# A decoder kernel: V projections one place later in the local attention, and the second cross attention's norm, maxima and pieces in another order

**Profile.** The page is one execution under the profiler, slowest core; times in us unless marked ns, Lnnn a source line. Parts: engine busy times, 40 slices in busy tenths (PEclk is TensorE's granted clock), DMA queues, the critical chain, the costliest instruction groups (busy, mean ns, idle before and its releaser), DMA issues.

```text
span 1686.8 us, 37575 instructions
## 1 busy us (share of the span) xinstructions
PE 1540.9 (91%) x15357; PEld 802.9 (48%) x15357; DVE 1166.2 (69%) x2022; ACT 925.2 (55%) x1626; POOL 623.9 (37%) x578
## 2 busy tenths in 40 slices
PE   7887668999999999889999999999999999999996
PEld 2544434455545554333645445463545545364553
DVE  5786485666667665347777777687778767778873
ACT  2435332444453444435667767666676766676673
POOL 5462000010010000105565655556565655556461
PEclk9999678999999999979999999999999999999998
DMA  7134200000000000203132322314142331324120
GB/s 248 39 123 171 77 8 1 7 22 1 22 22 1 22 1 1 96 1 127 35 123 87 101 106 68 134 40 135 51 136 86 89 130 32 132 68 136 70 67 13
DMA packets 52393, 119.38 MB, mean 71 GB/s; under 512 B 15488, under 2 KB 20352, under 8 KB 50816
## 3 DMA queue, kind: packets, MB, share of 16 engines
q1 hardware_dynamic: 52224, 116.99, 21.2%
HBM read 37.52 MB, written 0.52 MB: 23 GB/s over the span
## 4 chain that ended last, share of the span: by engine, by line
PE 70%; DVE 13%; ACT 8%; issue 4%; POOL 3%; DMA 1%; SPq 0%; DVEq 0%; ACTq 0%; POOLq 0%
PE ps L426 6%; PE ps L436 5%; PE ps L292 4%; PE ps L284 4%; PE ps L390 4%; PE ps L274 4%; PE ps L407 3%; PE ps L1674 3%; PE ps L1678 2%; PE ps L1620 2%; PE ps L1640 2%; PE ps L337 2%; PE ps L2138 2%; PE ps L2140 2%; PE ps L2146 2%
## 5 line engine op out<-in xcount | busy, mean ns | idle before, releaser
L724 POOL TENSOR_TENSOR big<-big 128x512 f32<-128x512 f32 x112 | 144.6, 1291 | 276.1 <-DMA big<-big 275.3
L733 POOL TENSOR_TENSOR big<-big,nm 128x384 f32<-128x384 f32 x224 | 185.0, 847 | 163.4 <-DVE nm L666 163.4
L624 DVE TENSOR_TENSOR big<-ps,big 128x512 f32<-128x512 f32 x224 | 153.7, 686 | 59.7 <-ACT sq L502 40.6
L2033 POOL TENSOR_TENSOR big<-big 128x512 f32<-128x512 f32 x24 | 31.2, 1321 | 415.7 <-ACT big L1808 415.7
L557 ACT ACTIVATE big<-big 128x384 f32<-128x384 f32 x224 | 109.4, 522 | 95.0 <-DVE big L676 94.1
L1947 DVE TENSOR_TENSOR big<-ps,fix 128x512 f32<-128x512 f32 x192 | 119.1, 683 | 55.1 <-PE ps L1620 54.7
L625 DVE TENSOR_TENSOR big<-ps,big 128x512 f32<-128x512 f32 x224 | 152.5, 681 | 0.0
L426 PEld LDWEIGHTS ps<-big 128*64 128x64 f32 x3584 | 120.5, 144 | 53.3 <-ACT big L569 32.1
L426 PE MATMUL ps<-big 128*64 128x64 f32 x3584 | 135.3, 231 | 11.6 <-ACT big L569 11.6
L725 POOL TENSOR_TENSOR big<-big 128x512 f32<-128x512 f32 x112 | 145.3, 1297 | 0.0
L673 DVE TENSOR_REDUCE nm<-ps 128x4 f32<-128x384 f32 x224 | 113.3, 547 | 36.3 <-PE ps L390 33.8
(11 more groups left out here) (304 smaller groups left out, 2847.9 us busy)
## 6 DMA issues: line engine op xcount, KB each, us to landing
big<-big SPq DMA_DIRECT2D x224, 256.0 KB, 2.4
big<-big SPq DMA_DIRECT2D x112, 128.0 KB, 2.4
big<-in_F_w SPq DMA_DIRECT2D x18, 512.0 KB, 3.7
big<-in_zero SPq DMA_DIRECT2D x8, 1088.0 KB, 12.6
big<-big SPq DMA_DIRECT2D x84, 64.0 KB, 2.0
big<-in_D_w SPq DMA_DIRECT2D x12, 256.0 KB, 3.1
big<-in_F_wo SPq DMA_DIRECT2D x6, 512.0 KB, 4.0
big<-in_F_w SPq DMA_DIRECT2D x6, 341.0 KB, 3.9
```

Of the source, the lines that this page charges most:

```text
L624: dve.tensor_tensor(tmp[:, i, w, :], ps[:, k, :], tb[:, 2 * w, :], ALU.mult).then_inc(*part.mark((key, b, p, 0)))
L724: pool.tensor_tensor(Q[:, p, :], tmp[:, i, 0, :], swp[:, i, 0:T], ALU.add).then_inc(*roped.mark((key, b, p)))
L733: pool.tensor_tensor(v, v, nm[:, p % 3, 16 + 4 * h:20 + 4 * h].unsqueeze(2).to_broadcast([128, 4, KW]), ALU.mult)\
```

**Old kernel.**

| | before |
|---|---|
| median of 3 runs (lowest, highest) | 1686.0 us (1683.37, 1690.14) |
| the profiled execution's own time, its span | 1688.78 us, 1686.8 us |
| TensorE busy in the span | 1540.9 us (91%) |
| VectorE, ScalarE, GpSimd busy | 1166.2 us (69%), 925.2 us (55%), 623.9 us (37%) |
| mean granted clock of TensorE | 0.948 |

**Task.**

```python
x = x + L0_attn(layernorm(x)); x = x + L0_xattn(layernorm(x), ctx); x = x + L0_ffn(layernorm(x))
x = x + L1_attn(layernorm(x))                      # stage D, 6 layers of linear attention
x = x + L1_xattn(layernorm(x), ctx)                # stage E
x = x + L1_ffn(layernorm(x))                       # stage F, below

def L1_xattn(q, kv):                               # 154 context tokens
    scores = einsum('bhqd,bhkd->bhqk', heads(q @ Wq.T + bq), heads(kv @ Wk.T + bk)) / sqrt(8)
    out = einsum('bhqk,bhkd->bhqd', softmax(scores), heads(kv @ Wv.T + bv))
    return merge(out) @ Wo.T + bo

def L1_ffn(x):
    for i in range(6):
        q, k, v = split(shift_tokens(x) @ Wqkv[i], 3)
        q, k = l2norm(q) * qs, l2norm(k) * ks      # then rotary tables with scales
        sim = einsum(q, k of the window) * 8       # 32 tokens back
        x = softmax(mask(sim)) @ v @ Wo[i] + x
        x = ffn(shift_tokens(x)) + x               # layernorm, gated GELU
    return x
```

**Patch.** In stage F the V projections 3, 4 and 5 each stand one slot later on TensorE and ScalarE, 6 and 7 follow, and 7 stands in step 1. In stage E the first sequence's score blocks 0 and 1 stand ahead of the other sequence's mean and variance matmuls, with ScalarE's square and root moved to match; the second sequence's maxima are taken in 8 groups of four banks instead of 16 of two, with the output projection and its sum behind them; the bank of that projection is 3 instead of 5. In the tail of stage D the first sequence's maxima are issued by twos.

```diff
@@ -313,18 +313,18 @@
                 if p in hooks:
                     hooks[p]()
             if l2:
-                a_v_pe(pe, key, b, 3)
                 if "up" in hooks:
                     hooks["up"]()
                 a_ss_pe(pe, key, b, NP // 2 - 1)
-                a_v_pe(pe, key, b, 4)
+                a_v_pe(pe, key, b, 3)
                 if "down" in hooks:
                     hooks["down"]()
                 a_spread_q_pe(pe, key, b, 0)
                 a_spread_k_pe(pe, key, b, 0)
+                a_v_pe(pe, key, b, 4)
             else:
                 a_v_pe(pe, key, b, 4)
-            a_v_pe(pe, key, b, 5)
+                a_v_pe(pe, key, b, 5)
 
         def a_ss_pe(pe, key, b, g):
 
@@ -446,11 +446,13 @@
                 if l2 and p == 0:
                     a_spread_k_pe(pe, key, b, 1)
                 if p == 0:
-                    a_v_pe(pe, key, b, 2 * NT - 2)
+                    a_v_pe(pe, key, b, 5 if l2 else 6)
                 if l2 and p + 2 < NP:
                     a_spread_k_pe(pe, key, b, p + 2)
                 if p == 0:
-                    a_v_pe(pe, key, b, 2 * NT - 1)
+                    a_v_pe(pe, key, b, 6 if l2 else 7)
+                if l2 and p == 1:
+                    a_v_pe(pe, key, b, 7)
                 if p in late:
                     late[p]()
                 if p >= 2:
@@ -521,7 +523,6 @@
                 if p in hooks:
                     hooks[p]()
             if l2:
-                a_v_act(act, key, b, 3)
                 if "up" in hooks:
                     hooks["up"]()
                 act.wait_ge(*full[5].at((key, b, "ss", NP // 2 - 1)))
@@ -531,9 +532,9 @@
                 act.activation(rn, rn, ACT.Exp, scale=-0.5, bias=eps5[:, 3:4]).then_inc(*n_ready.mark((key, b)))
                 act.wait_ge(*n_ready.at((key, b)))
                 act.activation(high, rn, ACT.Copy).then_inc(*high_out.mark((key, b)))
+                a_v_act(act, key, b, 3)
+                a_mid_act(act, key, b)
                 a_v_act(act, key, b, 4)
-                a_mid_act(act, key, b)
-                a_v_act(act, key, b, 5)
             else:
                 a_v_act(act, key, b, 4)
                 a_v_act(act, key, b, 5)
@@ -575,9 +576,11 @@
                 if l2 and p == 0:
                     a_k_norm_act(act, key, b, 1)
                 if p < 2:
-                    a_v_act(act, key, b, NT + 2 + p)
+                    a_v_act(act, key, b, (5 if l2 else 6) + p)
                 if l2 and p + 2 < NP:
                     a_k_norm_act(act, key, b, p + 2)
+                if l2 and p == 1:
+                    a_v_act(act, key, b, 7)
                 a_exp_act(act, key, b, p, l2)
                 if p >= 2:
                     a_merge_act(act, key, b, p - 2)
@@ -1280,7 +1283,7 @@
             dve.sem_inc(o_ready, 1)
 
 
-        E_OUT = (5, 5)
+        E_OUT = (3, 5)
 
         def e_max_pe(pe, b, u):
             t, j, hf = u // 4, u // 2 % 2, u % 2
@@ -1297,6 +1300,22 @@
                                  KB[b][rows, 2 * j:2 * j + 2, :].rearrange("p a b -> p (a b)"),
                                  start=True, stop=True, tile_position=(32 * r, 0))
             last.then_inc(*full[2 * hf + 1].mark(("E", b, "u", u)))
+
+        def e_max4_pe(pe, g):
+            t, j = g // 2, g % 2
+            if g == 0:
+                pe.wait_ge(*q_ready.at(("E", 1)))
+                pe.wait_ge(*kb_ready.at(1))
+            if g < 2:
+                take(pe, *range(4 * j, 4 * j + 4))
+            else:
+                pe.wait_ge(*e_max.at((1, 2 * (g - 2) + 1)))
+            for r in range(4):
+                rows = slice(32 * r, 32 * r + 32)
+                last = pe.matmul(ps[:, 4 * j + r, 0:2 * S], qtE[1][rows, 128 * t:128 * t + 128],
+                                 KB[1][rows, 2 * j:2 * j + 2, :].rearrange("p a b -> p (a b)"),
+                                 start=True, stop=True, tile_position=(32 * r, 0))
+            last.then_inc(*full[4 * j + 3].mark(("E", 1, "g", g)))
 
         def e_turn_pe(pe, b):
             for t in range(NT):
@@ -1357,10 +1376,10 @@
 
         def e_pe(pe):
             e_turn_pe(pe, 0)
+            e_score_pe(pe, 0, 0)
             norm_mean_pe(pe, "E1", 1, 6, x[:, cols(1)], (x_new.at(("D", 1)),))
-            e_score_pe(pe, 0, 0)
+            e_score_pe(pe, 0, 1)
             norm_var_pe(pe, "E1", 1, 7)
-            e_score_pe(pe, 0, 1)
             e_out_pe(pe, 0, 0)
             e_score_pe(pe, 0, 2)
             e_out_pe(pe, 0, 1)
@@ -1371,10 +1390,9 @@
             e_score_pe(pe, 0, 4)
             e_out_pe(pe, 0, 3)
             e_out_pe(pe, 0, 4)
-            for u in range(4 * NT):
-                if u == 8:
-                    e_y_pe(pe, 0)
-                e_max_pe(pe, 1, u)
+            for g in range(2 * NT):
+                e_max4_pe(pe, g)
+            e_y_pe(pe, 0)
             e_turn_pe(pe, 1)
             norm_mean_pe(pe, "F0", 0, 6, x[:, cols(0)], (x_new.at(("E", 0)),))
             e_score_pe(pe, 1, 0)
@@ -1393,9 +1411,7 @@
                 act.wait_ge(*full[0].at(("E", b, "max")))
                 act.activation(mT, ps[:, 0, :], ACT.Copy, scale=-1.0).then_inc(*e_neg.mark(b))
                 read(act, 0, e_neg, b)
-                if b == 0:
-                    norm_sq_act(act, "E1", 1, 6)
-                else:
+                if b == 1:
                     norm_sq_act(act, "F0", 0, 6)
                 for i in range(5):
                     if i >= 2:
@@ -1407,11 +1423,12 @@
                         act.wait_ge(*full[k].at(("E", b, "s", i, c_)))
                         act.activation(PT_[:, 4 * (i % 2) + c_, :], ps[:, k, :], ACT.Exp, scale=DS ** -0.5).then_inc(*e_exp.mark((b, i, c_)))
                         read(act, k, e_exp, (b, i, c_))
-                    if i == 0:
-                        if b == 0:
-                            norm_root_act(act, "E1", 1, 7, 0)
-                        else:
-                            norm_root_act(act, "F0", 0, 7, 0)
+                    if b == 0 and i == 0:
+                        norm_sq_act(act, "E1", 1, 6)
+                    if b == 0 and i == 1:
+                        norm_root_act(act, "E1", 1, 7, 0)
+                    if b == 1 and i == 0:
+                        norm_root_act(act, "F0", 0, 7, 0)
                     if (b, i) == (0, 2):
                         e_k_act(act, 1)
                         e_q_act(act, 1)
@@ -1437,6 +1454,15 @@
                 for r in (2 * hf, 2 * hf + 1):
                     read(dve, r, e_max, (b, u))
 
+        def e_max4_dve(dve, g):
+            t, j = g // 2, g % 2
+            dve.wait_ge(*full[4 * j + 3].at(("E", 1, "g", g)))
+            dve.tensor_reduce(mx[:, t, :].rearrange("p (r i) -> p r i", r=4)[:, :, 2 * j:2 * j + 2],
+                              ps[:, 4 * j:4 * j + 4, 0:2 * S].rearrange("p r (i k) -> p r i k", i=2), AX, ALU.max).then_inc(*e_max.mark((1, 2 * g + 1)))
+            if g >= 2 * NT - 2:
+                for r in range(4 * j, 4 * j + 4):
+                    read(dve, r, e_max, (1, 2 * g + 1))
+
         def e_divide_dve(dve, b):
             dve.wait_ge(*e_inv.at(b))
             dve.wait_ge(*full[6].at(("E", b, "o", 0)))
@@ -1446,12 +1472,11 @@
         def e_dve(dve):
             norm_dve(dve, "E1", 1, 6, x[:, cols(1)])
             e_kb_dve(dve, 1)
-            for u in range(4 * NT):
-                if u == 4:
+            for g in range(2 * NT):
+                if g == 1:
                     e_divide_dve(dve, 0)
-                if u == 10:
-                    out_dve(dve, "E", 0, Eb[:, 3:4], E_OUT[0])
-                e_max_dve(dve, 1, u)
+                e_max4_dve(dve, g)
+            out_dve(dve, "E", 0, Eb[:, 3:4], E_OUT[0])
             norm_sub_dve(dve, "F0", 0, 6, x[:, cols(0)])
             aside_dve(dve, 0)
             norm_mul_dve(dve, "F0", 0, x[:, cols(0)])
@@ -1766,21 +1791,22 @@
             norm_var_pe(pe, "E1", 0, 0)
             d_var1_pe(pe, l, c_)
             e_q_pe(pe, 0)
-            e_max_pe(pe, 0, 0)
-            e_max_pe(pe, 0, 1)
-            for f_ in range(4):
+            for f_ in (0, 2):
+                e_max_pe(pe, 0, f_)
+                e_max_pe(pe, 0, f_ + 1)
                 d_up_pe(pe, l, c_, f_)
-                if f_ > 0:
-                    e_max_pe(pe, 0, 1 + f_)
+                d_up_pe(pe, l, c_, f_ + 1)
+            e_max_pe(pe, 0, 4)
             e_max_pe(pe, 0, 5)
             d_down_pe(pe, l, c_, None, range(1))
+            e_max_pe(pe, 0, 6)
+            e_max_pe(pe, 0, 7)
             for f_ in range(1, 4):
-                e_max_pe(pe, 0, 5 + f_)
                 d_down_part_pe(pe, l, c_, f_)
-            for u in range(9, 13):
+            for u in range(8, 12):
                 e_max_pe(pe, 0, u)
             d_var2_pe(pe, l, c_)
-            for u in range(13, 16):
+            for u in range(12, 16):
                 e_max_pe(pe, 0, u)
 
         def d_pe(pe):
@@ -2044,12 +2070,14 @@
```

(6 more changed lines are left out.)

**After the run.** Change in run time: -1.2%.

| | before | after |
|---|---|---|
| median of 4 runs (lowest, highest) | 1687.84 us (1683.37, 1690.14) | 1666.84 us (1664.41, 1669.83) |
| ratio, 95% interval | | 0.988 (0.9851 to 0.9908) |
| profiled execution's own time, its span | 1688.78 us, 1686.8 us | 1669.83 us, 1667.9 us |
| TensorE busy in the span | 1540.9 us | 1531.1 us |
| mean granted clock of TensorE | 0.948 | 0.959 |

A forecast was written before the change was run, and what follows sets the result against it. TensorE was taken as the last stage's limit, TensorE and VectorE as the cross attention's path. Terms 14 + 3.5 + 5 + 2.5 = 25 us, taken as 22, gave 1664 us, range 1651 to 1678.

The forecast's parts named there:

- the V projections' move: Last stage, layer 1's local attention: V projections one place later fill the wait before each unit's first transposes; 14 us with clock.
- filled waiting: Last stage, before each unit's first transposes: a V projection fills the wait for GpSimd's scaling; 0.6 us a unit, 7 us.
- The clock's share: Last stage: the shorter gap keeps TensorE's clock up, 1.8 us a unit, a third of that counted, 7 us.
- The bank that was feared: Last stage, bank 5: a late V copy in all 12 units delays transposes over 1 us; about 1692 us, slower 0.04.
- The maxima by groups of four: Cross attention, second maxima: eight reductions over four banks, about 1.4 us each, with divide and sum about 15 us; 5 saved.
- The tail: Tail of the layers before the cross attention: pieces by twos run four short matmuls at once, saving about 2.5 us.
- the head of the cross attention: Cross attention, first scores: putting them ahead of the mean should save about 3.5 us by the first output.

**Why the prediction was right, and where it was not.**

**The main cause is the V projections' move, and it was forecast as it came.** The prediction put 14 us on the last stage: 7 of filled waiting and 7 of a clock that stays up. With that move alone the kernel took 1670.71 us, 15.4 us less than before; the whole change brought 21.0 us. In the two profiles the last stage is 14.6 us shorter: TensorE is idle for 8.2 us less and busy for 6.4 us less with the same matmuls. The transposes' own waits fell further, from 21.9 to 8.4 us (5.8 for GpSimd, 2.6 for the bank that ScalarE copies out of), but part of that came back as idle time elsewhere.

**The clock's share was right in kind and a little small.** The prediction read one unit, where the scores behind a wait of 1.49 us took 1.50 us and not 0.89, put 1.8 us on all that is slowed behind that wait, and counted it in a third of the units. With a useless matmul laid into the gap of the old kernel, no useful work moved, the time fell by 7.4 us: about half of the move's gain is the clock. The last stage alone was 9.8 us shorter with it (890.89 against 900.72 us), of which some 2.7 us are due to the profile of the kernel before, taken in an execution of 1688.78 us where the median of 16 was 1686.06. With V projection 7 alone moved into the gap, TensorE was idle for 1.4 us more than before in the last stage, and the kernel still took 6.8 us less. The scores had been slowed in ten of twelve parts of the stage, more often than a third, by amounts that differ from unit to unit; ten units at 1.8 us would have been 18 us, so the size of this term came out by two guesses that offset each other, how often and how much. The Trainium skill, TensorE: Matmul & The Clock Gate, "What's actually happening", says that the throttled state is the default and that activity releases it; the trace agrees with the second half, the granted clock being 0.50 from 1178 to 1184 us, behind the wait, and 1.00 again from 1186 us after TensorE had worked on. What the default is, no run here shows.

**The bank that was feared cost little.** The prediction named, as the way to a slower kernel, a V copy that lands late in bank 5 and holds the transposes. The wait is there, 2.6 us over the stage, 0.3 us at most.

**The maxima by groups of four were nearly right.** Five us were forecast and 4.1 came: the eight reductions took 1.40 us each in a row (1.44 alone), as estimated, but TensorE works at a clock of 0.69 there, and the second group waits 2.42 us for VectorE's divide of the first sequence's outputs to hand over bank 6.

**The tail was right.** 2.5 us were forecast from issuing the short matmuls by twos; it is 2.2 us shorter (3.4 us where the V projections stood as before). A pair takes 0.73 us in the chain where a single one took 0.72. The Trainium skill, TensorE: Matmul & The Clock Gate, "Part 3: Packing small matmuls — row/col tiling", says that matmuls at tile positions in different row groups of the array run at the same time; the trace agrees with those 0.73 and 0.72 us.

**The step that failed is the head of the cross attention.** The prediction said that scores ahead of the mean would save 3.5 us by the first output. The scores did come earlier: the exponentials began 3.75 us after the transposed maxima instead of 7.12 us, so 3.4 us sooner, as forecast. But the first outputs began 11.1 us after the transposed maxima, against 11.0 before. They take banks 6 and 7, and bank 7 holds the variance until ScalarE's root has read it; the change also moved that root from behind one block of exponentials to behind two. The kernel before already waited for this root, not for its scores:

```profile
701.17 1.07 PE L1348 MATMUL ps<-big 128*32 128x512 f32 x8 [0.35 <-ACTq L176]
```

In the changed kernel TensorE stood for 2.61 us at this place, and the outputs and scores behind ran in part at the lower clock (granted 0.50 from 701.5 to 703.5 us), which lost 1.6 us more by the second maxima. With the variance in bank 3 instead, the first outputs started 8.4 us after the transposes, with TensorE busy all the way to them, and the stretch from the transposes to the second maxima was 3.6 us shorter than in the changed kernel. So even with the bank out of the way the first outputs came 2.6 us sooner than before, and not 3.5. The bank was in the diff and in the code; the sum followed the data and not the bank.

**The whole.** 22 us were forecast, 21.0 measured; 1664 us against 1666.84. The head's missing 3.5 us and the 1.6 us behind it were partly made up by 1.0 us in the stretch behind the maxima, and the forecast had taken 3 us off its sum of 25 for such a loss. That the two totals lie 1 us apart is luck: the measured gain is known to about 5 us either way, and the two profiles give 18.9 us. What bears the forecast out is the last stage, 14 us against 14.6.

**What to carry to other kernels.**

When a busy TensorE has one wait of a microsecond and more per round, look at the matmuls behind it: if they are slower than their likes a step earlier, the wait costs twice, and a matmul from elsewhere in the round placed in it pays for itself and for the clock. Where none can be moved, splitting the wait into two shorter ones, or filling it with useless work, brought about half of the gain here. When work is put ahead of other work, follow its banks as well as its data: what reads a bank last, and where that reader's own place went, decides when the next user starts.

**What the runs showed of the hardware that was not expected.**

Waiting of nearly the same total acts differently by how it is cut. One wait of 1.49 us in a unit that was otherwise nearly all busy was followed by about four us of matmuls at the lower clock:

```profile
1178.90 0.54 PE L378 MATMUL ps<-band,identb 64*64 64x384 bf16 x4
1179.22 1.50 PE L390 MATMUL ps<-big 64*64 64x64 f32 x32
1180.65 0.60 PE L347 MATMUL ps<-xn,big 32*128 32x512 bf16 x2
1181.19 1.97 PE L426 MATMUL ps<-big 128*64 128x64 f32 x32
```

(before; the same groups take 0.36, 0.89, 0.39 and 1.15 us at full clock, so these four lost 1.8 us). TensorE's windows ahead of the wait and behind it (stretch, length, busy time, granted clock, DMA share, GB/s):

```profile
1174.00:1176.00 2.00, 2.00 (x40) 1.00 0.45 98
1180.00:1182.00 2.00, 2.00 (x36) 0.50 0.10 35
```

Two waits of 0.72 and 0.55 us in the same place, with V projection 7 moved between them, were followed by none. And the effect isn't regular: in the kernel before, with the same program in all twelve units, two of twelve parts of the stage kept full speed and one lost a microsecond in the scores alone. What decides it in a given unit was not tried; nor was the cut of the wait tested apart from the V projection that stood between its halves.
